# First layer's polynomial attention: scores of each sequence's own 64 keys, in 64-row halves with unpadded heads

## What was changed

Scores are made for each sequence alone: the keys of one sequence (64) are the weights and its 64 queries of four heads are the moving columns, in a 64x64 part of the array chosen by `tile_position`. The heads stay 16 wide; a chunk of 128 rows holds eight, and four copies of q, each with only one 16-row quarter of every 64 rows kept (a multiplication by a 0/1 column on ScalarE), keep the heads apart. Squares, masks and weights shrink from four tiles of 128x512 for each tile of tokens to two. The value sums are 32 matmuls with 64 rows and 64 weight columns in place of 16 with 128. q and k are turned together into one bank. The squaring for the heads' variance moves from VectorE to ScalarE, and the order of work in a step changes on VectorE, ScalarE and TensorE. The clearing of `qk` and `q_t` at the start goes.

```diff
@@ -105,7 +105,8 @@
     rows = lambda name: io[name].to_broadcast([P, io[name].shape[1]])
     keep["first"] = Operands(nc, keep["room"], {
         "w_qkv": io["w_qkv"], "w_out": io["w_out"], "cos": io["cos_self"], "sin": io["sin_self"],
-        "causal": io["causal_kq"], "ln_scale": rows("ln_scale"), "ln_bias": rows("ln_bias"), "gate_t": io["gate_inp"]})
+        "causal": io["causal_kq"], "quarter_rows": io["quarter_rows_16"],
+        "ln_scale": rows("ln_scale"), "ln_bias": rows("ln_bias"), "gate_t": io["gate_inp"]})
 
 
 def second_layer_operands(nc, io, keep):
@@ -1108,9 +1109,9 @@
     HEADS, D = 16, 16
     HALF = D // 2
     QK = 2 * HEADS
-    PAD = 32
-    STACK = P // PAD
-    GROUPS = HEADS // STACK
+    QUARTER = SEQ // D
+    UNITS, UNIT_HEADS = P // SEQ, CD * QUARTER
+    assert UNITS * UNIT_HEADS == HEADS
     x, ident = keep["x"], keep["ident"]
 
     with ExitStack() as ctx:
@@ -1128,16 +1129,18 @@
         sums, squared, centred = sb("sums", [P, QK]), sb("squared", [P, QK, D]), both(sb, "centred", [P, QK, D])
         head_var, head_root = sb("head_var", [P, QK]), sb("head_root", [P, QK])
         head_rstd, head_work = sb("head_rstd", [P, QK]), sb("head_work", [P, QK])
-        qk = sb("qk", [P, QK, PAD])
-
-        q_t = both(sb, "q_t", [P, GROUPS, STACK, P])
-        k_t = both(sb, "k_t", [P, GROUPS, P])
+        quarter_rows = keep["first"]["quarter_rows"]
+        qk = sb("qk", [P, QK, D])
+
+        q_apart = both(sb, "q_apart", [P, QUARTER, CD, P])
+        k_t = both(sb, "k_t", [P, CD, P])
         v1 = both(sb, "v1", [P, HEADS, D + 1])
-        squares = [sb(f"squares{g}", [P, STACK, P]) for g in range(GROUPS)]
-        masked = [sb(f"masked{g}", [P, STACK, P]) for g in range(GROUPS)]
-        weights = sb("weights", [P, HEADS, P])
+        squares = both(sb, "squares", [P, UNIT_HEADS, SEQ])
+        masked = both(sb, "masked", [P, UNIT_HEADS, SEQ])
+        weights = sb("weights", [P, UNITS, UNIT_HEADS, SEQ])
         inv_sum, att, att_t = sb("inv_sum", [P, HEADS, 1]), sb("att", [P, HEADS, D]), sb("att_t", [P, CD, P])
-        proj, side, score = both(ps, "proj", [P, 512]), both(ps, "side", [P, 512]), both(ps, "score", [P, STACK, P])
+        proj, side, score = both(ps, "proj", [P, 512]), both(ps, "side", [P, 512]), both(ps, "score", [P, CD, QUARTER, SEQ])
+        chunks = lambda a: a.rearrange("p (c n) -> p c n", c=CD)
         turn, late = ps("turn", [P, 512]), ps("late", [P, 512])
         xn_turned, values = ([a[:, n * DIM:(n + 1) * DIM] for a in side] for n in range(2))
 
@@ -1149,7 +1152,8 @@
         qkv_ready, v_kept, qk_ready = sem("qkv_ready"), sem("v_kept"), sem("qk_ready")
         centred_ready, pool_order = sem("centred_ready"), sem("pool_order")
         head_var_ready, head_root_ready = sem("head_var_ready"), sem("head_root_ready")
-        qk_turned, q_kept, k_kept = sem("qk_turned"), sem("q_kept"), sem("k_kept")
+        qk_turned, qk_kept = sem("qk_turned"), sem("qk_kept")
+        centred_made, squared_ready, blocks_carry = sem("centred_made"), sem("squared_ready"), sem("blocks_carry")
         scores_ready, squares_ready = sem("scores_ready"), sem("squares_ready")
         masked_ready, weights_ready = sem("masked_ready"), sem("weights_ready")
         sums_ready, att_ready = sem("sums_ready"), sem("att_ready")
@@ -1160,19 +1164,17 @@
         @block.gpsimd
         def _(pool):
             deviations.on_gpsimd(pool)
-            nc.gpsimd.memset(qk[:], 0.0)
             for u in range(2):
-                nc.gpsimd.memset(q_t[u][:], 0.0)
                 last = nc.gpsimd.memset(v1[u][:, :, D:D + 1], 1.0)
             last.then_inc(cleared, 1)
             pool.sem_inc(qk_ready, 2)
 
             def mask(t):
 
-                for g in range(GROUPS):
-                    pool.wait_ge(weights_ready, t * GROUPS + g + 1)
-                    pool.wait_ge(squares_ready, t * GROUPS + g + 3)
-                    nc.gpsimd.tensor_tensor(masked[g][:], squares[g][:], causal.to_broadcast([P, STACK, P]),
+                for g in range(UNITS):
+                    pool.wait_ge(weights_ready, t * UNITS + g + 1)
+                    pool.wait_ge(squares_ready, t * UNITS + g + 3)
+                    nc.gpsimd.tensor_tensor(masked[g][:], squares[g][:], causal.to_broadcast([P, UNIT_HEADS, SEQ]),
                                             ALU.mult).then_inc(masked_ready, 1)
 
             def scale_heads(t, u):
@@ -1180,8 +1182,8 @@
                 nc.gpsimd.tensor_tensor(centred[u][:], centred[u][:], scale.to_broadcast([P, QK, D]),
                                         ALU.mult).then_inc(pool_order, 1)
                 pool.wait_ge(pool_order, t + 1)
-                pool.wait_ge(qk_turned, t * 2 + 2)
-                nc.gpsimd.tensor_tensor(qk[:, :, 0:D], centred[u][:], bias.to_broadcast([P, QK, D]), ALU.add).then_inc(qk_ready, 1)
+                pool.wait_ge(qk_turned, t + 1)
+                nc.gpsimd.tensor_tensor(qk[:], centred[u][:], bias.to_broadcast([P, QK, D]), ALU.add).then_inc(qk_ready, 1)
 
             def step(back, turned):
                 if turned:
@@ -1196,7 +1198,7 @@
             order = Order(dve, vector_order)
             deviations.on_vector(dve)
             dve.sem_inc(tile_added, 1)
-            dve.sem_inc(weights_ready, GROUPS)
+            dve.sem_inc(weights_ready, UNITS)
             dve.wait_ge(cleared, 1)
 
             def rotate(t, u):
@@ -1211,9 +1213,11 @@
 
                 dve.wait_ge(qk_ready, t + 1)
                 order(nc.vector.tensor_reduce(sums[:], rot[:], AX_X, ALU.add))
-                order(nc.vector.scalar_tensor_tensor(centred[u][:], sums[:].unsqueeze(2).to_broadcast([P, QK, D]),
-                                                     -1.0 / D, rot[:], ALU.mult, ALU.add))
-                order(nc.vector.tensor_tensor(squared[:], centred[u][:], centred[u][:], ALU.mult))
+                nc.vector.scalar_tensor_tensor(centred[u][:], sums[:].unsqueeze(2).to_broadcast([P, QK, D]),
+                                               -1.0 / D, rot[:], ALU.mult, ALU.add).then_inc(centred_made, 1)
+
+            def find_variances(t, u):
+                dve.wait_ge(squared_ready, t + 1)
                 order(nc.vector.tensor_reduce(sums[:], squared[:], AX_X, ALU.add))
                 nc.vector.tensor_scalar(head_var[:], sums[:], 1.0 / D, LN_EPS, ALU.mult,
                                         ALU.add).then_inc(head_var_ready, 1)
@@ -1226,9 +1230,9 @@
 
             def weigh(t, u):
 
-                for g in range(GROUPS):
-                    dve.wait_ge(masked_ready, t * GROUPS + g + 1)
-                    nc.vector.tensor_tensor(weights[:, g * STACK:(g + 1) * STACK, :], masked[g][:], squares[g][:],
+                for g in range(UNITS):
+                    dve.wait_ge(masked_ready, t * UNITS + g + 1)
+                    nc.vector.tensor_tensor(weights[:, g, :, :], masked[g][:], squares[g][:],
                                             ALU.mult).then_inc(weights_ready, 1)
 
             def divide(t, u):
@@ -1257,11 +1261,13 @@
                 if back:
                     weigh(*back)
                 if front:
-                    scale_heads(*front)
+                    find_variances(*front)
                 if oldest:
                     measure_tile(*oldest)
-
-            staggered(dve, step, 5, order, 6 + 5 + 1)
+                if front:
+                    scale_heads(*front)
+
+            staggered(dve, step, 5, order, 4 + 5 + 1)
             moments.finish(dve)
 
         @block.scalar
@@ -1270,53 +1276,47 @@
             act.sem_inc(squares_ready, 2)
             act.wait_ge(cleared, 1)
 
-            def square(t, u, groups):
-                for g in groups:
-                    act.wait_ge(weights_ready, t * GROUPS + g + 1)
-                    act.wait_ge(scores_ready, t * GROUPS + g + 1)
-                    nc.scalar.activation(squares[g][:], score[g % 2][:], ACT.Square).then_inc(squares_ready, 1)
-
-            def keep_q(t, u):
-                act.wait_ge(qk_turned, t * 2 + 3)
-                for i in range(STACK):
-                    rows = slice(i * PAD, (i + 1) * PAD)
-                    last = nc.scalar.copy(q_t[u][rows, :, i, :], turn[rows, :].rearrange("p (g n) -> p g n", g=GROUPS))
-                last.then_inc(q_kept, 1)
-
-            def keep_k(t, u):
-                act.wait_ge(qk_turned, t * 2 + 4)
-                nc.scalar.copy(k_t[u][:], turn[:].rearrange("p (g n) -> p g n", g=GROUPS)).then_inc(k_kept, 1)
+            def square(t, u):
+                for g in range(UNITS):
+                    act.wait_ge(weights_ready, t * UNITS + g + 1)
+                    act.wait_ge(scores_ready, t + 1)
+                    nc.scalar.activation(squares[g][:], score[g][:].rearrange("p c i n -> p (c i) n"),
+                                         ACT.Square).then_inc(squares_ready, 1)
 
             def step(oldest, back, turned, front, ahead):
                 if back:
```

(91 more changed lines are left out.)

## The program it belongs to

```python
# x: (32, 64, 256), layernormed; H = 16 heads of D = 16
proj = x @ w_qkv
q, k, v = jnp.split(proj, 3, axis=-1)          # each to (b, n, H, D)
q, k = apply_rope(q, cos, sin), apply_rope(k, cos, sin)
q, k = layernorm(q, ln_scale, ln_bias), layernorm(k, ln_scale, ln_bias)   # over D, for each head
a = jnp.einsum('bhnd,bhmd->bhnm', q, k) ** 4
a = jnp.tril(a)
out = jnp.einsum('bhnm,bhmd->bhnd', a / jnp.sum(a, axis=-1, keepdims=True), v)
x = x + out @ w_out
```

## The kernel as it stood

| what | value |
|---|---|
| median of 3 runs | 2754.88 us (2754.8 to 2764.57) |
| profiled execution | 2760.74 us, span 2759.0 us |
| busy over the span | PE 87%, DVE 78%, ACT 51%, POOL 56% |
| first and last value sum (L1363) of the changed stage | 1487.7 and 1718.2 us |
| busy from 1545 to 1665 us, inside that stage | PE 94%, DVE 92%, ACT 41%, POOL 52% |
| granted TensorE clock there, mean of six stretches of 20 us | 0.83 of full |
| granted TensorE clock over the whole run | 0.92 of full |

### Its profile

How to read it: one execution, slowest core, us unless ns; L and a number is a source line. 1 busy time by engine, 2 the same in 40 slices (tenths; PEclk the granted TensorE clock), 3 DMA queues, 4 the chain that set the end, 5 groups by cost and what they waited for, 6 DMA issues and landing times. The chain is left out here.

```text
span 2759.0 us, 50018 instructions
## 1 busy us (share of the span) xinstructions
PE 2392.2 (87%) x15465; PEld 1295.5 (47%) x15465; DVE 2143.8 (78%) x3911; ACT 1420.5 (51%) x2759; POOL 1551.7 (56%) x1094
## 2 busy tenths in 40 slices
PE   7999599999999999999987998499999588688754
PEld 4444122222223222222224666389898466466543
DVE  5888677777777777777757996678888788577677
ACT  2111265555555555555533343388888456345365
POOL 0766477777777777777745554177777655000022
PEclk9999699999999999999998887599999699888877
DMA  5000000000000000000000000287788211000000
GB/s 161 21 0 0 24 24 24 23 23 23 23 23 23 23 23 23 23 23 23 11 1 1 0 0 0 100 313 259 259 268 243 69 46 31 1 0 0 1 8 23
DMA packets 57255, 149.76 MB, mean 54 GB/s; under 512 B 14752, under 2 KB 31072, under 8 KB 50912
## 3 DMA queue, kind: packets, MB, share of 16 engines
q0 software_dynamic: 14352, 88.49, 9.9%
q1 hardware_dynamic: 42832, 60.42, 7.4%
HBM read 119.71 MB, written 16.52 MB: 49 GB/s over the span
## 5 line engine op out<-in xcount | busy, mean ns | idle before, releaser
L943 ACT ACTIVATE xa0a_probs<-xa0a_score 128x512 f32<-128x512 f32 (+1 forms) x832 | 456.0, 598 | 412.6 <-PE xa0a_score L1036 411.8
L790 DVE TENSOR_REDUCE xa0a_part_max<-xa0a_wide 128x1 f32<-128x400 f32 (+1 forms) x1024 | 517.2, 566 | 160.0 <-PE xa0a_wide L1014 159.8
L741 POOL TENSOR_TENSOR xa0a_pool_added<-xa0a_pool_added,xa0a_probs 128x1024 f32<-128x1024 f32 x224 | 553.9, 2473 | 45.9 <-ACT xa0a_probs L943 32.0
L1047 PE MATMUL xa0a_value<-xa0a_probs,xa0a_values 128*64 128x512 f32 (+1 forms) x1664 | 443.2, 617 | 0.0
L1034 PE MATMUL xa0a_score<-xa0a_q_twice,xa0a_k_parts 128*128 128x512 f16 (+1 forms) x832 | 321.8, 387 | 10.7 <-ACT xa0a_probs L943 9.5
L1036 PE MATMUL xa0a_score<-xa0a_q_shift,xa0a_k_ones 128*128 128x512 f16 (+1 forms) x832 | 316.7, 381 | 0.0
L1034 PEld LDWEIGHTS xa0a_score<-xa0a_q_twice,xa0a_k_parts 128*128 128x128 f16 (+1 forms) x832 | 81.5, 98 | 357.6 <-ACT xa0a_probs L943 296.7
L741 POOL TENSOR_TENSOR xa0a_pool_added<-xa0a_probs 128x1024 f32<-128x1024 f32 x32 | 75.3, 2352 | 266.4 <-ACT xa0a_probs L943 266.4
L1871 PE MATMUL moep_made<-moep_x_t,moep_in_hi 128*128 128x256 f16 x1316 | 198.9, 274 | 4.4 <-issue 2.8
L1734 POOL TENSOR_TENSOR moep_hidden_lo<-moep_hidden,moep_hidden_hi 128x256 f16<-128x256 f32 x141 | 139.1, 999 | 61.7 <-ACT moep_hidden_hi L1766 61.0
L1014 PE MATMUL xa0a_wide<-xa0a_k_parts,xa0a_q_twice 64*128 64x401 f16 (+1 forms) x512 | 142.7, 342 | 18.4 <-DVE xa0a_part_max L790 12.9
(11 more groups left out here) (351 smaller groups left out, 5476.6 us busy)
## 6 DMA issues: line engine op xcount, KB each, us to landing
xa_kv<-in_ctx SPq DMA_DIRECT2D x32, 384.0 KB
lowered_rows<-moep_result SPq DMA_DIRECT2D x47, 256.0 KB, 3.2
xa0a_q_twice<-xa_queries SPq DMA_DIRECT2D x64, 128.0 KB, 2.3
xa0f_tall<-in_fold_tall SPq DMA_DIRECT2D x16, 384.0 KB, 3.1
xa0a_q_shift<-xa_queries SPq DMA_DIRECT2D x32, 128.0 KB, 2.2
keep_x<-in_x SPq DMA_DIRECT2D x4, 512.0 KB, 6.2
token_rows<-moer_rows SPq DMA_DIRECT2D x16, 128.0 KB, 1.7
keep_w_gating<-in_w_gating SPq DMA_DIRECT2D x1, 2048.0 KB, 15.5
```

Source lines behind the costliest of these rows:

```text
L741: nc.gpsimd.tensor_tensor(pool_added[:], so_far[:], probs[(c + j) % SLOTS][:], ALU.add).then_inc(pool_adds, 1)
L790: nc.vector.tensor_reduce(part_max[:, i // 4, i % 4:i % 4 + 1], wide[(FILLS + i) % RING][:, 0:n], AX_X, ALU.max).then_inc(wide_read, 1)
L943: nc.scalar.activation(probs[slot][0:rows, half * HALF_Q:(half + 1) * HALF_Q], score[half][0:rows, :], ACT.Exp).then_inc(probs_ready, 1)
L1047: last = nc.tensor.matmul(value[half * D_C:(half + 1) * D_C, :], values[j][0:n, c, :], probs[(c + j) % SLOTS][0:n, half * HALF_Q:(half + 1 ...
```

## Forecast, written ahead of the run

TensorE and VectorE were both nearly full, with VectorE the limit after: 2.4 us x 16 = 38 us, plus 3 us filling and draining, about 5 us clearing, 46 us saved; 2709 us predicted, within 2690 to 2730.

## On the chip

The kernel now needs 2.6% less time.

The kernel after takes 2685.14 us (median of 4 runs, 2680.54 to 2687.37) against 2755.08 us before (2754.8 to 2764.57). The ratio is 0.9738, with a 95% interval of 0.9716 to 0.976: 70 us less. The forecast was 2709 us, within 2690 to 2730, so the direction was right and the gain was half as large again as forecast.

The account below looks back on a forecast made before the run.

Parts of the forecast that it names:

- The two engines as joint limit: Changed stage before: TensorE 94% and VectorE 92% full, the step's loop running through both; VectorE the limit after.
- The scores' and value sums' cost: TensorE, per tile: scores from 5.1 to 1.1 us, value sums from 5.0 to 3.0 to 4.8 us.
- What VectorE loses: VectorE, per tile: halved weighing saves about 1.5 us, squaring moved to ScalarE 1.6 us, together 3.1 us.
- the sum: Changed stage: VectorE's 3.1 us less 0.7 us gives 2.4 us a tile, x 16 = 38 us; 46 us with start and ends.
- the 0.7 us a tile taken off for the hand-over to ScalarE and a lower clock: Changed stage's step: centred heads going to ScalarE and back, plus a possible clock below 0.83, cost 0.7 us together.
- the next division waits for TensorE's value sums: Loop closing a step: VectorE prepares, TensorE sums values, VectorE's next division waits; no gain was counted for this wait.
- Clearing, filling, draining: Ends of the changed stage: about 5 us saved by not clearing three large tiles, 3 us in filling and draining.

## Review

### Why the prediction had the direction right and the gain too small

**The main cause.** Before, the changed stage had two limits close to each other, TensorE on one side and VectorE with GpSimd on the other, and took 15.08 us a tile. The change relieves both sides, and a tile takes 10.96 us. With about TensorE's old amount of work put back into the new kernel (score matmuls issued four times, value sums twice; 2734.05 us) a tile takes 14.13 us. With the old work of VectorE and GpSimd put back and TensorE left relieved (2738.98 us) it takes 14.23 us. The relief of either side alone is worth about 1 us a tile, that of both is worth 4.1 us, 61.8 of the 68.0 us by which the stage got shorter. One thing relieves both: scores of own keys alone halve squares, masks and weights (VectorE and GpSimd) and let the scores (78.5 us of TensorE from the first to the last value sum before, 18.7 us after) and the value sums (76.1 and 35.3 us) run as 64x64 matmuls.

**The two engines as joint limit.** The prediction named TensorE and VectorE as nearly full and VectorE as the limit after. That was right: VectorE is busy for 95.16 of 100 us after, TensorE for 80.09.

**The scores' and value sums' cost.** It forecast 1.1 us a tile for the scores, from a later stage of the same form. Measured are 18.7 us for 228 records (the profiler has two for each float32 matmul), 1.3 us for the 16 of a tile. For the value sums it took 3.0 to 4.8 us, because it left open whether twice as many small matmuls overlap, and its lower bound came from a form with 128 rows. They do overlap: 960 records in 35.3 us are 2.4 us a tile, below the range. The Trainium skill, TensorEngine Tiling (Array Packing), section Key Properties, says that different tiles of the array can load weights and multiply in parallel. By that rule, the trace agrees as far as it goes: a record lasts 207 ns, but one follows another every 37 ns. It doesn't prove it, since the records overlapped in the 128x128 form too (264 ns each, one every 149 ns).

**What VectorE loses: 3.1 us a tile forecast, 3.4 us measured** (13.87 busy us a step before, 10.43 after). That the two are so close is in part luck, for the loss is of another make than the sum had it. The squaring was put at 1.6 us of work. It is 0.69 us: with the squares alone put back on VectorE the instruction took 0.69 us each of 16 times and the kernel 2696.26 us, 11 us more. The other 0.95 us, and 0.83 us of the normalising that the sum didn't have at all (1.24 us before, 0.41 us after), was VectorE held up inside its instructions while GpSimd worked. Part of it comes back elsewhere, since the second half of the rotation now meets the masks (1.00 us before, 1.48 us after). The Trainium skill, SBUF — State Buffer, section Who interferes with whom, says that VectorE and GpSimd share one pair of ports, that a VectorE instruction with two inputs in SBUF contends for it with a GpSimd instruction that reads SBUF, and that the one that comes second is blocked till the first ends. The trace agrees: before, a squaring that took 1.64 us ended 0.55 us behind the last mask, while the reduction over the rotated heads, with one input, took 0.69 us in all 16 tiles.

**How much the held-up time is worth.** With VectorE's own work of before put back (squares, and each weighing done twice), the kernel took 2707.65 us; with GpSimd's masks done twice as well, 2738.98 us, the stage 25.6 us longer. So, with VectorE's work of before in place, the halved masks on GpSimd, an engine that was busy 52% of the time and whose 2.8 us a tile the sum gave no term, are worth as much as all of VectorE's own work that went (25.1 us).

**The step that failed: the 0.7 us a tile taken off for the hand-over to ScalarE and a lower clock, with VectorE's idle time left as it was.** The sum was 3.1 - 0.7 = 2.4 us a tile. Neither cost showed: VectorE waited 0.6 us in nine steps for ScalarE's squares, and from the first to the last division the granted clock was 0.82 before and 0.81 after, though TensorE's busy share fell from 93% to 79%. And a term was missing: VectorE's idle time fell from 1.2 to 0.5 us a step. The prediction itself said that the next division waits for TensorE's value sums, and put the end of that wait at nothing. Before, this wait was 8.6 us from 1520 to 1680 us, in five waits; after, there was none from 1500 to 1600 us. So a step got 3.44 + 0.68 = 4.12 us shorter. The fifteen steps gave 61.8 us where the sum had 38 us; these 23 us are nearly the whole miss of 24 us. By the step, 1.4 of the 1.7 us missed are this allowance and this wait, and 0.3 us is VectorE's loss put too low.

**Clearing, filling, draining.** Forecast were 5 us for the clearing of three large tiles at the start, which the change leaves out, and 3 us for the filling and draining of the pipeline; measured 4.3 us for the clearing, 1.9 us for the filling and nothing for the draining.

**What stays open.** Either side alone holds a tile at about 14.2 us, and before it took 15.08 us. The last 0.9 us was not isolated. The two sides may have waited for each other in turn: steps before took by turns 14.2 to 14.5 and 16.1 to 16.7 us, while with VectorE's and GpSimd's work put back all steady steps took 14.5 to 14.6 us. The clock has a part too, of unknown size: with TensorE's work put back, steps took 16.0 to 16.7 us at a granted clock of 0.81 to 0.83 and 13.5 to 13.6 us at 1.00, and before it was 0.83. Nor was the new order on ScalarE and TensorE tried by itself. The new order on VectorE was: with the statistics of the finished tile moved back behind the scaling of the heads the kernel took 2698.56 us, and its stage 223.8 us against 217.3 us. And the squares on ScalarE together with the statistics ahead of the scaling, put into the kernel before with all tiles at their old size, took 2735.10 us, 20 us less than before, with TensorE busy for 98.6% of the time.

### What to carry to other kernels

Where two engines are both over 90% busy in a pipeline, estimate the step for each side as if the other were free; the relief of one side alone ends at the other. And a wait of one engine for the other that the change ends belongs in the sum as a gain. Before a VectorE row is taken as work, compare its min with its median and look for the same shape elsewhere: 0.69 against 1.64 us is a wait for GpSimd, and then GpSimd's instructions, however idle that engine is, belong in the sum. An instruction placed just ahead of a GpSimd operation rather than just behind its start can get three times as fast (0.41 against 1.24 us here) with the same work.

### What was not expected of the hardware

- A float32 normalising (128x256) on VectorE took 0.41 us by itself and 1.24 us when GpSimd had begun 0.18 us earlier to scale 128x512 (1.26 us).
- Value sums as 64x64 matmuls on the two diagonal quarters of the array: 37 ns a record and twice the records, against 149 ns a record as 128x128 (76.1 us for 510).
- The granted clock hardly moved when TensorE went from 93% to 79% busy from the first to the last division (0.82 and 0.81). In shorter stretches it did: 0.88 from 1500 to 1600 us after, 0.50 from 1620 to 1640 us.
